# Preloading the attention mask into the score banks with ScalarE, and a shorter reciprocal root, in a twelve-layer transformer kernel

## What was changed

The mask is kept in float32 in SBUF and ScalarE copies it, spread over the 16 heads, into S late in the step, after the last softmax has left the banks; TensorE's eight mask products are gone and its score products add onto the copied values. One pair of products at the head of each stack writes the banks once before the first copy. The transpose of the stream tile goes to the upper half of H[0], which the feed-forward part also uses, and is done earlier in the step, as is ScalarE's copy of it; ScalarE's copy of the key halo moves to the beginning of the step. The reciprocal root takes eight operations (nine in odd steps), two pairs of which don't wait for each other. VectorE's addition of the attention residual moves from the even step to the odd step before it.

```diff
-MAGIC = float(0x5F3759DF - (1 << 22) - (1 << 31))
+MAGIC = float(0x5F3759DF)
+ROOT_SCALE = 13.337610077832958
+ROOT_A, ROOT_B = -4.242983285433979, 5.267728268699376
+ROOT_C, ROOT_D = -0.9037228865329221, 1.7074410403605584
...
-        mask = sb("mask", [P, 2, 2, SLOTS], BF16)
+        mask = sb("mask", [P, 2, SLOTS])
         ident = sb("ident", [P, P])
-        ident_b = sb("ident_b", [P, P], BF16)
...
-                half, t, r = (H[1][:, W2T + n * 64 + a:W2T + n * 64 + b] for n in range(3))
-                y, u, dst = ny[:, a:b], nu[:, a:b], rn[s % 2][:, a:b]
-
-                def chained(op):
+                scaled, t = (H[1][:, W2T + n * 64 + a:W2T + n * 64 + b] for n in range(2))
+                y, u, r, dst = ny[:, a:b], nu[:, a:b], nr[:, a:b], rn[s % 2][:, a:b]
+
+                def counted(op):
                     op.then_inc(root_step, 1)
                     root_steps[0] += 1
+
+                def chained(op):
+                    counted(op)
                     dve.wait_ge(root_step, root_steps[0])
 
                 if s % 2:
                     wait(dve, y1_ps, st.duos((s - 5) // 2))
                 else:
                     wait(dve, mix_ps, st.duos((s - 4) // 2))
+                if st.duo_on(7):
+                    d = st.duo(7)
+                    dve.wait_ge(var_done, st.duos(d))
+                    wait(dve, xn_done, st.duos(d - 1))
+                    counted(dve.tensor_scalar(H[1][:, W2T + 2 * HEADS:W2T + b], ss[:, 2 * HEADS:b], EPS, ROOT_SCALE,
+                                              ALU.add, ALU.mult))
                 if st.on(1):
                     dve.wait_ge(red_q, st.tiles(s))
                     dve.wait_ge(red_k, st.tiles(s))
                     wait(dve, rot_k, st.tiles(s - 2))
-                    chained(dve.tensor_scalar(H[1][:, W2T:W2T + 2 * HEADS], ss[:, 0:2 * HEADS], 1e-24, 0.5, ALU.max, ALU.mult))
-                if st.duo_on(7):
-                    d = st.duo(7)
-                    dve.wait_ge(var_done, st.duos(d))
-                    wait(dve, xn_done, st.duos(d - 1))
-                    chained(dve.tensor_scalar(H[1][:, W2T + 2 * HEADS:W2T + b], ss[:, 2 * HEADS:b], EPS, 0.5, ALU.add, ALU.mult))
-                chained(dve.tensor_scalar(y.bitcast(I32), half.bitcast(I32), -0.5, MAGIC, ALU.mult, ALU.add))
-                chained(dve.tensor_tensor(t, half, y, ALU.mult))
-                chained(dve.tensor_tensor(t, t, y, ALU.mult))
-                chained(dve.scalar_tensor_tensor(y, t, 1.5, y, ALU.subtract, ALU.mult))
-                chained(dve.tensor_tensor(t, half, y, ALU.mult))
+                    counted(dve.tensor_scalar(H[1][:, W2T:W2T + 2 * HEADS], ss[:, 0:2 * HEADS], 1e-24, ROOT_SCALE,
+                                              ALU.max, ALU.mult))
+                dve.wait_ge(root_step, root_steps[0])
+                chained(dve.tensor_scalar(y.bitcast(I32), scaled.bitcast(I32), -0.5, MAGIC, ALU.mult, ALU.add))
+                chained(dve.tensor_tensor(t, scaled, y, ALU.mult))
                 chained(dve.tensor_tensor(r, t, y, ALU.mult))
-                chained(dve.tensor_scalar(u, r, 1.5, -2.5, ALU.mult, ALU.add))
-                chained(dve.tensor_tensor(t, r, u, ALU.mult))
-                dve.scalar_tensor_tensor(dst, t, 1.875, y, ALU.add, ALU.mult).then_inc(root_done, 1)
+                counted(dve.scalar_tensor_tensor(t, r, ROOT_C, r, ALU.add, ALU.mult))
+                counted(dve.scalar_tensor_tensor(u, r, ROOT_A, r, ALU.add, ALU.mult))
+                dve.wait_ge(root_step, root_steps[0] - 1)
+                chained(dve.scalar_tensor_tensor(y, t, ROOT_D, y, ALU.add, ALU.mult))
+                dve.scalar_tensor_tensor(dst, u, ROOT_B, y, ALU.add, ALU.mult).then_inc(root_done, 1)
...
-                if even and st.duo_on(6):
-                    d = st.duo(6)
-                    c0 = duo_col(d)
-                    dve.wait_ge(y1_ps, st.duos(d))
-                    lo, hi = stream[0:HALF, c0:c0 + W2T], stream[HALF:P, c0 + 1:c0 + 1 + W2T]
-                    dve.tensor_tensor(lo, H[1][0:HALF, 0:W2T], lo, ALU.add)
-                    dve.tensor_tensor(hi, H[1][HALF:P, 0:W2T], hi, ALU.add).then_inc(res1, 1)
...
+                if not even and st.duo_on(5):
+                    d = st.duo(5)
+                    c0 = duo_col(d)
+                    dve.wait_ge(y1_ps, st.duos(d))
+                    lo, hi = stream[0:HALF, c0:c0 + W2T], stream[HALF:P, c0 + 1:c0 + 1 + W2T]
+                    dve.tensor_tensor(lo, H[1][0:HALF, 0:W2T], lo, ALU.add)
+                    dve.tensor_tensor(hi, H[1][HALF:P, 0:W2T], hi, ALU.add).then_inc(res1, 1)
...
+                def keep_stream(u):
+                    act.wait_ge(xw_ps, st.tiles(u))
+                    wait(act, mean_ps, st.tiles(u - 3))
+                    wait(act, shifted[(u + 1) % 3], 32 * shifts(st.block, u - 2))
+                    if u == 0:
+                        act.wait_ge(zero_done, st.block + 1)
+                    act.activation(x_win[u % 3][:, 1, :], H[0][:, W2T:W2T + D], ACT.Copy).then_inc(xw_sb, 1)
+
                 u, even = st.unit(0), st.s % 2 == 0
+                if st.on(2):
+                    v = u - 2
+                    here, there = k_t[v % 2], k_t[1 - v % 2]
+                    act.wait_ge(kt_sb, 2 * st.tiles(v))
+                    wait(act, scores_ps, st.tiles(v - 1))
+                    act.activation(there[:, :, 0:WIN], here[:, :, P:P + WIN], ACT.Copy, scale=decay[:, 0:1])\
+                       .then_inc(halo, 1)
...
                     act.wait_ge(xnt_ps, st.duos(d))
+                    if st.on(0):
+                        act.wait_ge(xw_ps, st.tiles(u))
                     wait(act, h_ps, HCH * st.duos(d - 1))
                     act.activation(xn_t, H[0][:, 0:W2T], ACT.Copy).then_inc(xnt_sb, 1)
+                if not even and st.on(0):
+                    keep_stream(u)
...
                     act.wait_ge(cen_ps, st.duos(d))
+                    if st.on(0):
+                        act.wait_ge(xw_ps, st.tiles(u))
                     wait(act, root_done, st.roots(2 * (d - 1) + 6))
                     for j in range(2):
                         last = act.activation(junk[:, j * P:(j + 1) * P], H[0][:, j * P:(j + 1) * P], ACT.Square,
                                               scale=float(D) ** -0.5,
                                               accum_out=ss[:, 2 * HEADS + j:2 * HEADS + j + 1])
                     last.then_inc(var_done, 1)
+                if even and st.on(0):
+                    keep_stream(u)
...
-                if st.on(0):
-                    act.wait_ge(xw_ps, st.tiles(u))
-                    wait(act, mean_ps, st.tiles(u - 3))
-                    wait(act, shifted[(u + 1) % 3], 32 * shifts(st.block, u - 2))
-                    if u == 0:
-                        act.wait_ge(zero_done, st.block + 1)
-                    act.activation(x_win[u % 3][:, 1, :], S[:, 512:512 + D], ACT.Copy).then_inc(xw_sb, 1)
+                if st.on(1):
+                    v = u - 1
+                    if v == 0:
+                        act.wait_ge(primed, st.block + 1)
+                        act.wait_ge(const_in, 16 * CONST_DMAS)
+                    wait(act, prob_done, st.tiles(v - 1))
+                    act.activation(S[:].rearrange("p (h k) -> p h k", k=SLOTS),
+                                   mask[:, min(v % TILES, 1), :].unsqueeze(1).to_broadcast([P, HEADS, SLOTS]),
+                                   ACT.Copy).then_inc(masked, 1)
                 if st.on(2):
                     v = u - 2
-                    here, there = k_t[v % 2], k_t[1 - v % 2]
-                    act.wait_ge(kt_sb, 2 * st.tiles(v))
-                    wait(act, scores_ps, st.tiles(v - 1))
-                    act.activation(there[:, :, 0:WIN], here[:, :, P:P + WIN], ACT.Copy, scale=decay[:, 0:1])\
-                       .then_inc(halo, 1)
...
+                def turn_stream(u):
+                    wait(pe, xw_sb, st.tiles(u - 1))
+                    if u == 0:
+                        pe.wait_ge(start_lo, 4 * st.block + 4)
+                        pe.wait_ge(start_hi, 4 * st.block + 4)
+                    c0 = PAD + u % TILES * P
+                    pe.transpose(H[0][:, W2T:W2T + D], stream[:, c0:c0 + P], ident[:]).then_inc(xw_ps, 1)
...
+                if not even and st.on(0):
+                    wait(pe, res2, st.duos((u - 9) // 2))
+                    turn_stream(u)
...
+                        for e in range(2):
+                            last = pe.matmul(S[:, e * 512:(e + 1) * 512], spare[:],
+                                             spare[:].unsqueeze(1).to_broadcast([P, 4, P]), start=True, stop=True)
+                        last.then_inc(primed, 1)
...
+                    wait(pe, xw_sb, st.tiles(u - 1))
+                    if d == 0 and st.block == 0:
+                        pe.wait_ge(center_done, 1)
                     for j in range(2):
```

(40 more changed lines are left out.)

## What the kernel has to compute

```python
def attn_layer(x, Wqkv, qs, ksc, Wo):
    q, k, v = heads(split(x @ Wqkv))
    q, k = rotate(l2norm(q) * qs), rotate(l2norm(k) * ksc)
    # per window of 32 queries, 64 keys
    sim = einsum('bhwie,bhwje->bhwij', q, k) * QK_SCALE
    sim = where(mask, -finfo.max, sim)
    return merge(softmax(sim) @ v) @ Wo
def ffn_layer(x, g, bln, W1, b1, W2, b2):
    xn = (x - mean(x)) / sqrt(var(x) + 1e-5) * g + bln
    a, gate = split(xn @ W1 + b1)
    return a * gelu(gate) @ W2 + b2
def stack(x):
    for i in range(6):
        x = attn_layer(shift_tokens(x), ...) + x
        x = ffn_layer(shift_tokens(x), ...) + x
    return x
x = x + 0.5 * stack(layernorm(x))
x = x + global_attention(layernorm(x))
x = x + 0.5 * stack(layernorm(x))
```

## The kernel as it stood

| what | value |
|---|---|
| median of the runs | 3358.1 us |
| profiled execution, its span | 3360.9 us |
| TensorE matmul busy | 3215.3 us (96%) |
| VectorE busy | 2961.8 us (88%) |
| GpSimd busy | 2540.7 us (76%) |
| ScalarE busy | 2509.5 us (75%) |
| TensorE clock granted, 300 to 1500 us | 1.00 of full speed |

### Its profile

How to read it: one execution, slowest core, us unless ns; L and a number is a source line. 1 busy time by engine, 2 the same in 40 slices (tenths; PEclk the granted TensorE clock), 3 DMA queues, 4 the chain that set the end, 5 groups by cost and what they waited for, 6 DMA issues and landing times. The chain is left out here.

```text
span 3360.9 us, 103452 instructions
## 1 busy us (share of the span) xinstructions
PE 3215.3 (96%) x41952; PEld 2172.9 (65%) x41952; DVE 2961.8 (88%) x5371; ACT 2509.5 (75%) x4368; POOL 2540.7 (76%) x1365
## 2 busy tenths in 40 slices
PE   5999999999999999998997899999999999999998
PEld 3666666666666666665564566666666666666665
DVE  6989999989989989995677899999999999999995
ACT  4777778778778778783686678777777878777774
POOL 6888888878888888881003988888888888888881
PEclk8999999999999999999898999999999999999999
DMA  3101001001000000001000000010010010000000
GB/s 85 54 6 36 25 7 35 26 13 29 26 22 19 26 22 6 7 6 50 1 2 34 6 7 6 7 38 7 6 38 6 6 38 6 16 28 7 6 6 15
DMA packets 61773, 65.93 MB, mean 20 GB/s; under 512 B 17654, under 2 KB 54774, under 8 KB 57974
## 3 DMA queue, kind: packets, MB, share of 16 engines
q1 hardware_dynamic: 61302, 59.31, 5.9%
HBM read 37.26 MB, written 9.44 MB: 14 GB/s over the span
## 5 line engine op out<-in xcount | busy, mean ns | idle before, releaser
L489 POOL TENSOR_TENSOR arena<-arena 128x1024 f32<-128x1024 f32 x384 | 723.0, 1904 | 386.2 <-DVE arena L594 386.2
L482 POOL TENSOR_TENSOR arena<-arena 128x1024 f32<-128x1024 f32 x384 | 907.0, 2362 | 31.0 <-DVE arena L604 1.1
L473 POOL TENSOR_TENSOR arena<-arena 128x1024 f32<-128x1024 f32 x384 | 767.4, 1998 | 43.9 <-ACT arena L851 30.7
L1103 PE MATMUL ps_a<-w_qk,stream 128*128 128x512 f32 x1536 | 755.2, 614 | 12.7 <-DVE arena L604 11.7
L1118 PE MATMUL ps_h<-arena,w_vo 128*128 128x256 f32 x3072 | 727.5, 380 | 8.0 <-DVE arena L594 4.4
L851 ACT ACTIVATE arena<-ps_a 128x512 f32<-128x512 f32 x768 | 418.9, 601 | 295.3 <-PE ps_a L1103 286.1
L1118 PEld LDWEIGHTS ps_h<-arena,w_vo 128*128 128x128 f32 x3072 | 560.6, 190 | 81.9 <-issue 8.9
L604 DVE TENSOR_TENSOR arena<-ps_a,arena 128x1024 f32<-128x1024 f32 x384 | 466.8, 1216 | 41.6 <-ACT arena L851 27.3
L610 DVE TENSOR_REDUCE arena<-arena 128x16 f32<-128x1024 f32 x384 | 462.7, 1205 | 36.0 <-ACT arena L857 36.0
L1096 PE MATMUL ps_t<-ident,arena 128*128 128x128 f32 x3072 | 403.5, 275 | 30.6 <-ACT arena L862 20.4
L857 ACT ACTIVATE arena<-arena 128x1024 f32<-128x1024 f32 x384 | 413.5, 1077 | 8.4
(11 more groups left out here) (168 smaller groups left out, 4965.1 us busy)
## 6 DMA issues: line engine op xcount, KB each, us to landing
w_qk<-fWqkv SPq DMA_DIRECT2D x12, 1024.0 KB, 5.3
arena<-arena SPq DMA_DIRECT2D x192, 48.0 KB, 1.9
vo_scr<-w_vo SPq DMA_DIRECT2D x6, 1024.0 KB, 5.0
w_vo<-vo_scr SPq DMA_DIRECT2D x6, 1024.0 KB, 7.4
arena<-fWqkv SPq DMA_DIRECT2D x6, 512.0 KB, 7.6
arena<-fWo SPq DMA_DIRECT2D x6, 512.0 KB, 8.2
arena<-arena SPq DMA_DIRECT2D x192, 16.0 KB, 1.8
w<-fW SPq DMA_DIRECT2D x12, 192.0 KB, 6.4
```

Of the source, the lines that this page charges most:

```text
L473: pool.tensor_tensor(swapped.rearrange("p (c d) -> p c d", d=DH), raw[n].rearrange("p (c d) -> p c d", d=DH), tab.unsqueeze(1).to_broadcas ...
L482: pool.tensor_tensor(r, r, swapped, ALU.add).then_inc(add_s, 1)
L489: pool.tensor_tensor(r, r, rn[u % 2][:, n * HEADS:(n + 1) * HEADS].unsqueeze(2) .to_broadcast([P, HEADS, DH]), ALU.mult).then_inc(rot_s, 1)
L1103: last = pe.matmul(A[:, n * 512:(n + 1) * 512], stream[:, c0:c0 + P], w_qk[:, u // TILES % 2, off:off + 512], start=True, stop=True)
```

## Measured

The edit saved 2.2% of the run time.

The kernel after takes 3285.6 us (median of four runs, 3282.72 to 3287.77), the kernel before 3357.76 us beside it: a ratio of 0.9783, 95% interval 0.9770 to 0.9796, or 72 us less. The prediction named 40 us less; the way was right, the size was not, and the time lies at the very low edge of the range (3285 to 3348 us).

The account below looks back on a forecast made before the run. The prediction took a loop through several engines, not one engine's total, to set the steady steps' pace. It summed -65 + 29 = -36 us, and some 4 us less in fill and drain, to 3318 us, range 3285 to 3348 (8 of 10).

Parts of the forecast that it names:

- the eight mask products taken off TensorE: TensorE, between means and scores: the products lie on the loop, so 0.34 us a step goes, 65 us over 192 steps.
- ScalarE's 1.02 us copy: ScalarE, before the scores: the mask copy should fit, narrowly, into 1.16 us a step of idling for the means.
- The way to a loss that the prediction named: Odd steps: ScalarE falls behind, the whole mask copy precedes the scores, 96 times 1.02 us, about 3416 us; slower overall 0.12.
- 29 us charged for the stream copy: ScalarE, odd steps: the copy moves ahead of key evacuation and gelu, costing 0.3 us in 96 steps; free in even steps.
- what they give back becomes waiting: VectorE: the shorter root's saving, about 0.5 us a step, mostly becomes waiting; the moved residual likewise costs little.
- 4 us less in fill and drain: Fill and drain steps, where the roots are exposed: some 4 us less.

## Looking back

### Why the time fell by more than was predicted

- **Main cause.** The kernel took 72 us less, and 40 us were forecast. Nearly all of the gain is the eight mask products taken off TensorE between the means and the scores. They stood on the loop that sets the step (projection, ScalarE's queue, softmax on VectorE, means, scores, next projection), and took 0.34 us in each of 192 steps: 65 us. With only the products put back on TensorE in place of ScalarE's mask copy, and everything else of the change kept, the kernel took 1.0005 of the time before (0.9996 to 1.0015), and the scores started 0.34 us later in even and in odd steps. The prediction had this term, and its size in the steady steps was right.

- **The copy that replaces them fits.** The prediction said that ScalarE's 1.02 us copy falls into time in which ScalarE waited for the means. It does: it ends 0.45 us before the scores in odd steps and 1.6 us before them in even ones (medians). A second such copy in every step cost 43 us, and by the medians it delayed odd steps alone (0.55 us each). The way to a loss that the prediction named, the whole copy standing before the scores in odd steps, is shut by those 0.45 us.

- **The step that failed: 29 us charged for the stream copy.** The prediction held that the copy of the stream tile, 0.30 us in its row and now ahead of ScalarE's evacuation of the keys (its copy of the projected keys out of PSUM), would delay 96 odd steps by 0.3 us each. It cost nothing: with that copy done twice, the time stayed where it was (0.9779 of before, against 0.9783). Without the 29 us the prediction's own sum is 69 us less, near the 72 measured. Two things were wrong. The row's 0.30 us is how long one copy takes from start to end; ScalarE starts its next instruction 0.15 us after the copy's start. And in odd steps the key evacuation doesn't wait for ScalarE's queue but for TensorE's key projection. In the kernel before:

```profile
2327.22 1.88 PE L1103 MATMUL ps_a<-w_qk,stream 128*128 128x512 f32 x4
```

```profile
2327.95 1.07 ACT L862 ACTIVATE arena<-ps_t 128x512 f32<-128x512 f32 x2
2329.14 1.09 ACT L851 ACTIVATE arena<-ps_a 128x512 f32<-128x512 f32 x2
```

  That projection ended at 2329.10 (2327.22 + 1.88), and the evacuation (L851) started at 2329.14, though ScalarE's row before it (L862) had ended at 2329.02. ScalarE could have started earlier still: where nothing holds the keys up, in even steps, it starts them 0.48 us after the second of the two copies in the row before, and in odd steps that took 0.72 us (medians). So the slack was 0.24 us before, 0.19 us in the kernel after and 0.04 us with the copy done twice; a third copy would stick out by some 0.1 us (an estimate from these spacings).

- **What the prediction left out: the transpose moved on TensorE too.** In odd steps the stream transpose now stands ahead of the key projection and delays it by 0.11 us (6.52 to 6.63 us from the step's first projection). In even steps it used to stand right before the means, on the loop. The kernel before, an even step:

```profile
2349.21 0.27 PE L1241 MATMUL ps_s<-ident,stream 128*128 128x128 f32 x1
2349.41 0.70 PE L1113 MATMUL ps_a<-arena 32*128 32x512 f32 x2
```

  The means started 0.20 us after the transpose; once it was gone, they started 0.11 us sooner in the step (12.00 to 11.89). The two cancel, and that they do is chance. The kernel with the products back on TensorE shows both, 0.11 us later in odd and 0.11 us earlier in even steps, and has the period of the kernel before, 30.51 us for two steps. The prediction had no term for either. No run moved the transpose back alone, so that it is the cause of both is read from the rows.

- **Roots and residual.** The prediction said that what they give back becomes waiting. It does, for the most part. With the ten-operation root and the residual in the even step, the kernel took about 11 us more than the kernel after. The shorter root saves 0.70 us in even and 0.84 us in odd steps (0.5 us was reckoned with), which would be 148 us if VectorE were the limit; instead VectorE's waits for ScalarE fell by 0.65 us a step when the old root came back. Of the 16 us between the two profiled executions, 6 lie before, between and after the stacks' steps, 4 are 0.05 us in each pair of steady steps, and 6 lie in steps that are longer than usual; where the last two come from was not tested.

- **The sum again.** Forecast were 65 us less in the steady steps, 29 us back, and 4 us less in fill and drain. Measured were 65 us less in the steady steps, nothing back, and 8.5 us less before, between and after the stacks' steps. That last term was too small by half: 6 of the 8.5 us went again with the old root and the residual in the even step, none with the products back on TensorE. Together it is 73.5 us, against 72 measured. The profiled execution of the kernel after was the quickest of its runs, 80 us under that of before; the difference between 73.5 and 80 us lies in irregular steps, those that take longer than the usual 15.2 and 14.6 us. The next projection starts 1.41 us after the scores; summed over both stacks, what went beyond that was 24 us in the kernel before and 27 us in the one with the products back, and 11 to 16 us in the four without mask products. Why these stalls are fewer was not tried.

### What to carry to other kernels

Price an instruction added to an in-order queue by the distance to the next start, not by its row's duration, and only if the instruction behind it really waits for that queue: look which of its releasers ended last, and by how much. When an operation moves, charge the place that it goes to and credit the place that it leaves, on every engine that takes part (here the transpose on TensorE as well as the copy on ScalarE). And where the steps keep four engines busy at 86 to 99% (the kernel after, 2160 to 2400 us), only what lies on the loop shortened them: 0.34 us of TensorE on it was worth 65 us, 0.70 to 0.84 us of VectorE beside it some 11.

### What the runs showed of the hardware that was not expected

The shorter root keeps an intermediate in SBUF, so that three of its operations take both inputs from SBUF. The first of them (L599) took 0.85 us on average and up to 2.01 us instead of 0.20 in 32 of 198 cases, each time while GpSimd was at work, and it ended 0.06 us after GpSimd's operation. In the other 166 no GpSimd operation was running at its start, or one that had at most 0.14 us to go (50 cases). The kernel after, VectorE and then GpSimd:

```profile
245.59 0.68 DVE L599 SCALAR_TENSOR_TENSOR ps_h<-arena 128x34 f32<-128x34 f32 x1
```

```profile
243.85 2.37 POOL L486 TENSOR_TENSOR arena<-arena 128x1024 f32<-128x1024 f32 x1
```

GpSimd ends at 246.22, the operation at 246.27. The Trainium skill, "SBUF — State Buffer", section "Who interferes with whom", says that a VectorE instruction with two SBUF inputs contends with a GpSimd instruction that reads SBUF, and that whichever issues first holds the port pair that the two share for its whole instruction while the other blocks; this trace agrees: it waited all 32 times that GpSimd had longer than 0.14 us to go. The waiting is 21 us in all, and it seems to have cost little: of the 23 such steps behind the first eight of a stack, 20 still took the usual 15.2 or 14.6 us.

GpSimd's product with the rotary table took 2.00 us before (L473, mean 1999 ns) and 2.36 us in the kernel after and in all four experiments, among them the one with the old root. What these five have in common is one more small buffer ahead of the tables, which moves them by 34 words; that the address is the cause was not tested. GpSimd has time left even so: it still waits for the roots, 14.0 us in 16 steps (2160 to 2400 us).
